# Graph attention stack on 8 cores: x in long runs, weight splitting on GpSimd, first head scale at another place, whole-row scaling, other start and tail orders

## The chip, the cores and the metric

One Trainium2 chip, 8 cores. Each core computes 2 of the 16 batches by the same program, with no exchange between cores. The metric is the device time of the slowest core in microseconds; lower is better.

## The reference

Four pre-norm graph attention layers over x (16, 1024, 128) with one adjacency matrix of 1024 x 1024 (3% ones). Layer 1 has 8 heads and applies its mask after the softmax, so that the entries masked out become a huge negative number.

```python
h = relu(layernorm(x)); x = x + gat0(h)       # softmax of the masked scores
h = relu(layernorm(x)); x = x + heads1(h)     # 8 heads
h = relu(layernorm(x)); x = x + gat2(h)       # as gat0, then elu
h = relu(layernorm(x)); x = x + gat3(h)       # as gat0

# gat0, gat2, gat3:
e = leaky_relu(s_src[:, :, None] + s_dst[:, None, :], 0.2)
out = softmax(where(adj > 0, e, NEG), axis=-1) @ (h @ W)
# heads1, for each head:
att = where(adj > 0, softmax(leaky_relu(s1 + s2)), -9e15)
out_h = sigmoid(att @ (h @ W[head]))
out = sum(out_h * avg_w[head]) + avg_b
```

## The kernel before

The work of a core is 22 "maps" of 1024 x 1024, each in 8 tiles of 128 x 1024: 2 of layer 0, 16 of layer 1 (8 heads of each batch), 2 of layer 2 and 2 of layer 3. VectorE builds a tile as max(row, column) * mask, and TensorE multiplies it with the values (`products`). For a head, ScalarE takes the signs of row minus column, TensorE sums them (`sign_sums`), VectorE makes the denominators from the sums (`head_scale`), SyncE sends them through DRAM to one row on all partitions (`spread_scale`), VectorE scales the head's result (`head_work`), TensorE projects it (`project`), ScalarE takes the tanh, and VectorE adds it to x (`weigh`); this runs one to three maps behind the tiles. `head_scale` of head m-1 and `project` of head m-1 stand at tile 6 of map m, on VectorE and TensorE, and `head_work` of head m-1 stands at tile 3 of map m+1. At the start x comes first, then the adjacency; in the tail, each layer's statistics, turning and values are placed among the products of the map before it. Every engine runs its instructions in the order of the program.

Of the kernel before, what the change touches and what calls it, by code (L numbers as in the profile page):

```python
# [5 lines left out]
FP32 = mybir.dt.float32  # L6
# [53 lines left out]
TURN_AT, VALUES_AT = 4, 5  # L60
# [3 lines left out]
WARM_UP = 76  # L64
# [20 lines left out]
WORK_AT, SCALE_AT, PROJECT_AT = 3, 6, 6  # L85
ROWS = 3
# [37 lines left out]
def gat_stack(nc, x_h, adj_t_h, w_in_h, w_out_h, a_h, avg_w_h, avg_b_h, out_h):  # L124
    with ExitStack() as ctx:
# [136 lines left out]
        x_in = [sem(f"x_in{i}") for i in range(B)]  # L262
# [76 lines left out]
        @block.sync  # L339
        def _(sp):  # L340
            sp.dma_start(x[:, 0], x_h[0].rearrange("(t p) d -> p t d", p=P)).then_inc(x_in[0], 16)

            sp.wait_ge(x_in[0], 16)
            for jt in range(T):
                sp.dma_start(adj_rows[:, jt, :], adj_t_h[jt * P:(jt + 1) * P, :]).then_inc(adj_in[jt], 16)
                if jt == 0:
                    sp.dma_start(x[:, 1], x_h[1].rearrange("(t p) d -> p t d", p=P)).then_inc(x_in[1], 16)
            sp.dma_start(w_out[:, 1:W_HEADS], w_out_h[:, 1:W_HEADS]).then_inc(w_rest_loaded, 16)
            sp.dma_start(w_wide[:, 1:, 0:D], w_in_h[:, 1:W_HEADS, :]).then_inc(w_rest_loaded, 16)
            sp.dma_start(w_out[:, W_HEADS:], w_out_h[:, W_HEADS:]).then_inc(w_out_loaded, 16)  # L350
            sp.dma_start(w_heads[:], w_in_h[:, W_HEADS:, :]).then_inc(heads_loaded, 16)
            sp.dma_start(avg_w[:], avg_w_h).then_inc(heads_loaded, 16)
            sp.dma_start(avg_b[:], avg_b_h).then_inc(heads_loaded, 16)
            def store_row_exps(b):
                sp.wait_ge(row_exps_ready, b + 1)
                sp.dma_start(row_exps_d[b].rearrange("h (t p) -> (h t) p", p=P), head_rows[:]).then_inc(row_exps_out, 16)
                sp.wait_ge(row_exps_out, 16 * (b + 1))

            def spread_row(m):

                b, hd = batch_of(m), head_of(m)
                wait_row_free(sp, m)
                sp.dma_start(r_row[:, m % ROWS, :], row_exps_d[b, hd:hd + 1].to_broadcast([P, N])).then_inc(row_in[m % ROWS], 16)

            def spread_scale(m):

                i = m - FIRST_HEAD
                sp.wait_ge(scale_ready, i + 1)
                for quad in range(QUADS):
                    sp.dma_start(scales_d[i, :, quad * SQ:(quad + 1) * SQ],  # L370
                                 scale_t[quad * SQ:quad * SQ + T, :]).then_inc(scale_out, 16)
                sp.wait_ge(scale_out, 16 * QUADS * (i + 1))
                wait_for(sp, acc_read, 2 * (m - 1))
                row = scales_d[i:i + 1].rearrange("o t p -> o (t p)")
                sp.dma_start(scale_row[:, i % 2, :], row.to_broadcast([P, N])).then_inc(scale_in[i % 2], 16)

            store_row_exps(0)
            spread_row(FIRST_HEAD + 1)
            spread_row(FIRST_HEAD + 2)
            for m in range(FIRST_HEAD, LAST_HEAD + 1):  # L380
                spread_scale(m)
                if m == FIRST_HEAD + 5:
                    store_row_exps(1)
                if m + 3 <= LAST_HEAD:
                    spread_row(m + 3)
            for m in (MAPS - 2, MAPS - 1):
                b = batch_of(m)
                out_v = out_h[b].rearrange("(t p) d -> p t d", p=P)
                for half in range(2):

                    sp.wait_ge(acc_read, 2 * m + half + 1)
                    ts = slice(TH * half, TH * half + TH)
                    sp.dma_start(out_v[:, ts], x[:, b, ts]).then_inc(out_done, 16)
            sp.wait_ge(out_done, 16 * 2 * B)
# [3 lines left out]
        def _(pool):  # L398
# [28 lines left out]
            def add_base(b):  # L427


                pool.wait_ge(acc_read, 2 * (b + 1))  # L430
                pool.wait_ge(centred, 2 * (norm_index(1, b) + 1))
                pool.wait_ge(base_steps, 3)
                nc.gpsimd.tensor_tensor(x[:, b], x[:, b], base1[:].unsqueeze(2).to_broadcast([P, T, D]),
                                        ALU.add).then_inc(base_added, 1)
# [20 lines left out]
            add_base(0)  # L455
            inverse_root(1, 1)
            add_base(1)
# [11 lines left out]
        def _(dve):  # L469
# [22 lines left out]
            def row_stats(layer, b, half):  # L492
                if layer == 0:
                    dve.wait_ge(x_in[b], 16)
# [173 lines left out]
            def head_scale(m):  # L668
# [19 lines left out]
                nc.vector.tensor_scalar(minus_den[:], minus_den[:], -0.5, None, ALU.mult).then_inc(head_recip, 1)  # L688
                dve.wait_ge(head_recip, 2 * i + 1)
# [3 lines left out]
                dve.wait_ge(head_recip, 2 * i + 2)  # L693
# [3 lines left out]
            def head_work(m):  # L697
# [4 lines left out]
                wait_for(dve, projected, 2 * i)  # L702
                for half in range(2):
# [27 lines left out]
            def split_h(b):  # L731

                dve.wait_ge(h_ready, b + 1)

                wait_for(dve, off_done, 2 * b)
                nc.vector.tensor_scalar(h_part[:, 0], h[:, b], H_SCALE, None, ALU.mult).then_inc(part0, 1)
# [37 lines left out]
            def split_weights(b):  # L774

                dve.wait_ge(exps_ready, b + 1)
                nc.vector.tensor_scalar(batch_cols[:, b, MINUS_Q], batch_cols[:, b, Q], -1.0, None, ALU.mult)
                nc.vector.tensor_copy(weights[:, 0], batch_cols[:, b, U])
                nc.vector.tensor_tensor(weights[:, 1], batch_cols[:, b, U], batch_cols[:, b, Q],
                                        ALU.mult).then_inc(weights_ready, 1)  # L780
                dve.wait_ge(weights_ready, b + 1)
                part = weight_part[:, b].rearrange("p t h c w -> p c (t h) w")
                left = weights[:].rearrange("p c t h -> p c (t h)")
                nc.vector.tensor_copy(part[:, :, :, 0], left).then_inc(high_part, 1)
                dve.wait_ge(high_part, b + 1)
                nc.vector.tensor_tensor(left, left, part[:, :, :, 0], ALU.subtract).then_inc(weights_rest, 1)
                dve.wait_ge(weights_rest, b + 1)
                nc.vector.tensor_copy(part[:, :, :, 1], left).then_inc(mid_part, 1)
                dve.wait_ge(mid_part, b + 1)
                nc.vector.tensor_tensor(part[:, :, :, 2], left, part[:, :, :, 1],  # L790
                                        ALU.subtract).then_inc(weights_split, 1)

# [24 lines left out]
            tile(0, 0)  # L817
            moments(0, 1)
            centre(0, 1)
            make_mask(1)  # L820
            make_mask(2)
            tile(0, 1)
            make_mask(3)
            tile(0, 2)
# [18 lines left out]
            tile(1, 4)  # L843
            read_cols(0)
# [6 lines left out]
            for m in range(FIRST_HEAD, LAST_HEAD + 1):  # L851
                for k in range(T):
                    tile(m, k)
                    if m == FIRST_HEAD:
                        if k == 1:
                            split_weights(0)
                        if k == 2:
                            split_h(0)
                        if k == 5:
                            make_base()  # L860
                        if k == T - 1:
                            finish_masked(FIRST_HEAD - 1)
# [12 lines left out]
                    if m == FIRST_HEAD + 6 and k == 2:  # L875
                        split_weights(1)
# [12 lines left out]
                    if k == SCALE_AT and m > FIRST_HEAD:  # L889
# [37 lines left out]
            scale_values(l3_a)  # L927
            finish_group(l2_b, range(EARLY_TARGETS[l2_b]))
            tile(l3_a, 0)
            finish_group(l2_b, range(EARLY_TARGETS[l2_b], T))  # L930
            tile(l3_a, 1)
            tile(l3_a, 2)
            for half in range(2):
                elu(1, half)
                row_stats(3, 1, half)
                if half == 0:
                    tile(l3_a, 3)
# [17 lines left out]
        def _(act):  # L955
# [100 lines left out]

            def head_r_exps(b):
# [14 lines left out]
            def off_copy(b, half):  # L1072
# [3 lines left out]
                                     scale=NEG_BIG / H_SCALE).then_inc(off_ready, 1)  # L1076
# [23 lines left out]
            def tanh(m):  # L1100
# [5 lines left out]
                                     scale=0.5).then_inc(tanh_ready, 2)  # L1106

            def last_head():

                i = HEAD_MAPS - 1  # L1110
                for half in range(2):
# [3 lines left out]
                                         ACT.Tanh, scale=0.5).then_inc(tanh_ready, 1)  # L1115
# [33 lines left out]
            scale_h(0)  # L1149
            for m in range(FIRST_HEAD, LAST_HEAD + 1):  # L1150
# [8 lines left out]
                if m < LAST_HEAD:  # L1159
                    scale_head_values(m + 1)  # L1160
                if m == FIRST_HEAD:
                    off_copy(0, 0)
                    off_copy(0, 1)
                if m == FIRST_HEAD + 2:
                    copy_ht(1, 1)
                    scale_h(1)
                if m == FIRST_HEAD + 4:
# [38 lines left out]
            copy_row(l3_a)  # L1206
            scale_elu(l2_b, range(EARLY_TARGETS[l2_b]), step + 1)
# [3 lines left out]
            copy_mean(l3_a)  # L1211
# [8 lines left out]
        def _(pe):  # L1220
# [401 lines left out]
            for k in range(T):  # L1622
# [5 lines left out]
                if k == VALUES_AT:  # L1628
                    values(l3_a)
                    spread_max(l3_a)  # L1630
                    add_empty(l2_b)
            source_row(l3_a)
            late_products(l2_b)
            mean(l3_a)
# [48 lines left out]
```

## Time and profile before

| what | measured |
|---|---|
| time, median of 3 | 453.12 us (452.93 to 455.25) |
| profiled execution | 451.77 us, span 450.0 us on the slowest core |
| busy: TensorE, VectorE, ScalarE, GpSimd | 424.0, 384.8, 257.7, 65.0 us |
| TensorE busy and its granted clock, 12 to 24 us | 5.37 of 12 us, 1.00 |
| the same, 24 to 36 us | 11.92 of 12 us, 0.86 |
| the same, 90 to 110 us | 16.09 of 20 us, 0.91 |
| the same, 110 to 350 us | 239.87 of 240 us, 1.00 |
| the same, 390 to 410 us | 15.37 of 20 us, 1.00 |
| the same, 410 to 430 us | 19.21 of 20 us, 0.91 |
| VectorE busy, 60 to 75, 75 to 90, 90 to 110 us | 14.79 of 15, 14.83 of 15, 17.81 of 20 us |
| one projection (16 matmuls), at 126.02 us | 1.78 us |
| the signs of the first head, 8 tiles on ScalarE | from 68.56 us, for 8.43 us |
| the first signs' sums on TensorE | from 86.79 us |
| the split of the first weights on VectorE | from 66.23 us to 68.47 us |
| an addition over 128x1024 with the base, on GpSimd | 2.77 us |
| a cast 128x128 on GpSimd, mean of 6 | 918 ns |
| a store of 256 KB of the output, issue to landing | 2.3 us |

Busy time is that of instructions; TensorE's granted clock is the share of its full speed that the throttle let through. The stretches count from the span's start.

### The profile page before, as it was taken

The numbers are of one execution on the slowest core, as the hardware profiler recorded it, in microseconds if no ns is written. First come the engines' busy times: TensorE is split into PE (matmuls) and PEld (weight loads), VectorE is DVE, ScalarE is ACT, GpSimd is POOL, SyncE is SP. The second block draws the span as 40 slices with busy tenths as digits, with TensorE's granted clock in tenths as the row PEclk, the third lists the DMA queues.
The fourth block names the chain that finished last, engine by engine and source line by source line (L and its number), as shares of the span: only waits on it lengthen the run. The fifth ranks groups of instructions, "written<-read, shape, count | busy, mean of one in ns | idle before, by whom it ended". The sixth has DMA issues, their size and how long they took to land.

```text
span 450.0 us, 7098 instructions; the slowest of 8 cores (446.9 to 450.0 us)
## 1 busy us (share of the span) xinstructions
PE 424.0 (94%) x2704; PEld 275.4 (61%) x2704; DVE 384.8 (86%) x702; ACT 257.7 (57%) x408; POOL 65.0 (14%) x66
## 2 busy tenths in 40 slices
PE   7589989996999999999999999999999999987996
PEld 7489973444455455454555545555545488987896
DVE  4759789998989899886897999978989896969694
ACT  2557349393985876766776678668578013333300
POOL 2156202220000000000000200000500002615250
PEclk9989999998999999999999999999999999998999
DMA  4950002003211202113022021120210200000011
GB/s 113 283 204 1 1 28 69 1 0 95 94 37 58 96 1 93 51 47 96 0 95 94 0 96 37 58 93 7 89 48 0 83 12 4 1 1 0 2 48 47
DMA packets 12450, 24.59 MB, mean 55 GB/s; under 512 B 2304, under 2 KB 7168, under 8 KB 12416
## 3 DMA queue, kind: packets, MB, share of 16 engines
q1 hardware_dynamic: 11984, 24.00, 16.6%
q8 instruction: 21, 0.34, 0.3%
q10 hardware_dynamic: 432, 0.14, 0.2%
q14 instruction: 13, 0.11, 0.1%
HBM read 22.95 MB, written 1.18 MB: 54 GB/s over the span
## 4 chain that ended last, share of the span: by engine, by line
PE 69%; DVE 23%; issue 3%; DMA 3%; ACT 2%; SPq 0%; DVEq 0%; ACTq 0%
PE ps L1345 37%; PE ps L1353 15%; DVE tiles L624 10%; PE ps L1466 6%; PE ps L1246 3%; PE ps L1450 2%; PE ps L1429 2%; PE ps L1227 1%; DVE stats L504 1%; DMA x_all<-x_in 1%; DMA scale_row<-scales_d 1%; DVE work_t L712 1%; DVE work_t L709 1%; DVE x_all L650 1%; DVE h L530 1%
## 5 line engine op out<-in xcount | busy, mean ns | idle before, releaser
L1345 PE MATMUL ps<-tiles,v 128*128 128x512 f32 x512 | 229.8, 597 | 1.1 <-DVE tiles L624 1.1
L624 DVE SCALAR_TENSOR_TENSOR tiles<-r_row,batch_cols,mask_gt 128x1024 f32<-128x1024 f32 x127 | 162.2, 1305 | 19.3 <-PE ps L1345 19.1
L1345 PEld LDWEIGHTS ps<-tiles,v 128*128 128x128 f32 x512 | 93.6, 190 | 106.9 <-issue 102.1
L1097 ACT ACTIVATE sign<-r_row,batch_cols 128x1024 bf16<-128x1024 f32 x128 | 136.1, 1137 | 33.3 <-PE ps L1450 30.0
L1353 PE MATMUL ps<-v,tiles 128*128 128x129 f32 x768 | 94.2, 282 | 8.8 <-DVE tiles L624 4.9
L1353 PEld LDWEIGHTS ps<-v,tiles 128*128 128x128 f32 x768 | 90.7, 197 | 11.1 <-DVE tiles L624 5.5
L405 POOL TENSOR_TENSOR rstd<-var_eps,minus_half 128x8 f32<-128x8 f32 x8 | 17.4, 2176 | 243.6 <-DVE var_eps L515 243.6
L1466 PEld LDWEIGHTS ps<-w_heads,work_t 128*128 128x128 f32 x256 | 32.4, 199 | 13.0 <-issue 11.9
L1105 ACT ACTIVATE z<-ps 128x1024 f32<-128x1024 f32 x15 | 15.4, 1024 | 42.1 <-issue 25.0
L1466 PE MATMUL ps<-w_heads,work_t 128*128 128x128 f32 x256 | 33.5, 284 | 4.5 <-DVE work_t L712 4.2
L1085 ACT ACTIVATE v<-h,batch_cols 128x128 f32<-128x128 f32 x120 | 36.5, 390 | 0.0
L624 DVE SCALAR_TENSOR_TENSOR tiles<-r_row,q,mask_gt 128x1024 f32<-128x1024 f32 x28 | 35.8, 1306 | 0.0
L963 ACT ACTIVATE h_t<-ps 128x512 f32<-128x512 f32 x16 | 8.8, 592 | 36.6 <-PE ps L1227 36.6
L709 DVE TENSOR_TENSOR work_t<-ps,scale_row 128x512 f32<-128x512 f32 x32 | 21.9, 683 | 1.9 <-DMA scale_row<-scales_d 1.9
L712 DVE TENSOR_TENSOR work_t<-work_t,off 128x512 f32<-128x512 f32 x32 | 22.4, 699 | 1.1
L720 DVE SCALAR_TENSOR_TENSOR x_all<-z,half_w,x_all 128x1024 f32<-128x1024 f32 x15 | 19.2, 1279 | 1.3 <-ACT z L1105 1.2
L417 POOL CAST mean_high<-mean_rows 128x128 bf16<-128x128 f32 x6 | 5.5, 918 | 95.3 <-ACT mean_rows L984 95.3
L1450 PEld LDWEIGHTS ps<-sign,weight_part 128*6 128x6 bf16 x512 | 10.9, 85 | 11.9 <-issue 10.6
L624 DVE SCALAR_TENSOR_TENSOR tiles<-r_row,q,mask_ne 128x1024 f32<-128x1024 f32 x14 | 17.7, 1301 | 0.0
L504 DVE BATCH_NORM_STATS2 stats<-x_all 128x6 f32<-128x128 f32 x64 | 13.4, 278 | 4.4 <-DMA x_all<-x_in 4.0
L1450 PE MATMUL ps<-sign,weight_part 128*6 128x256 bf16 x512 | 16.7, 273 | 0.0
L1429 PE MATMUL ps<-mask_off,h_part 128*128 128x512 bf16 x64 | 14.5, 379 | 0.0
(149 smaller groups left out, 330.8 us busy)
## 6 DMA issues: line engine op xcount, KB each, us to landing
scale_row<-scales_d SPq DMA_DIRECT2D x16, 512.0 KB, 4.2
r_row<-row_exps_d SPq DMA_DIRECT2D x15, 512.0 KB, 5.2
tiles<-adj_t_in SPq DMA_DIRECT2D x8, 512.0 KB, 11.9
x_all<-x_in SPq DMA_DIRECT2D x2, 512.0 KB, 8.3
scales_d<-scale_t SPq DMA_DIRECT2D x64, 1.0 KB
out<-x_all SPq DMA_DIRECT2D x4, 256.0 KB, 2.3
off<-w_out_in SPq DMA_DIRECT2D x1, 512.0 KB, 11.4
w_heads<-w_in_in SPq DMA_DIRECT2D x1, 512.0 KB, 8.9
```

Of the source, the lines that this page charges most:

```text
L504: last = nc.vector.bn_stats(stats[:, it, :], x[:, b, it, :])
L624: nc.vector.scalar_tensor_tensor(tiles[:, k, :], r_row[:, m % ROWS, :], q_j, mask[:, k, :], ALU.max, ALU.mult).then_inc(tile_ready, 1)
L709: nc.vector.tensor_tensor(work_t[:, ns], acc_t(m, half), scale_row[:, i % 2, ns], ALU.mult).then_inc(acc_read, 1)
L712: nc.vector.tensor_tensor(work_t[:, ns], work_t[:, ns], off_t[:, b, ns], ALU.add).then_inc(work_ready, 1)
L720: nc.vector.scalar_tensor_tensor(x[:, b], z[:], half_w[:, head_of(m):head_of(m) + 1], x[:, b], ALU.mult, ALU.add).then_inc(x_done, 1)
L1085: last = nc.scalar.activation(v[:, par, jt, 0:D], h[:, b, jt, :], ACT.Copy, scale=batch_cols[:, b, U, jt, hd:hd + 1])
L1097: nc.scalar.activation(sign[:, k, :], r_row[:, m % ROWS, :], ACT.Sign, bias=batch_cols[:, b, MINUS_Q, k, hd:hd + 1]).then_inc(sign_ready, 1)
L1345: last = nc.tensor.matmul(acc_t(m, half), v[:, m % 2, k, 0:D], tiles[:, k, half * HALF:(half + 1) * HALF], start=(k == 0), stop=(k == T - 1))
L1353: last = nc.tensor.matmul(acc(m, it, 0, V1), tiles[:, k, it * P:(it + 1) * P], v[:, m % 2, k, 0:V1], start=new_bank, stop=(k == T - 1), sk ...
L1429: last = nc.tensor.matmul(off_ps(b, half), h_part[:, part, jt, :], mask_off[:, jt, half * HALF:(half + 1) * HALF], start=(jt == 0 and part ...
L1450: last = nc.tensor.matmul(sums_ps[lo:lo + 6].rearrange("p (t n) -> p t n", n=SQ), weight_part[:, b, k, hd].rearrange("p c w -> p (c w)"), ...
L1466: last = nc.tensor.matmul(aux_a[:, it // TH, (it % TH) * D:(it % TH + 1) * D], work_t[:, it * P:(it + 1) * P], w_heads[:, hd, :], start=Tr ...
```

## The change

- The host lays x out as (batch, partition, tile, feature), so that a partition's share of a batch is one run of 4 KB; the output is laid out alike. The first batch of x is loaded in two halves with a semaphore each; the second batch follows the second piece of the adjacency. TensorE's warm-up is 56 matmuls, not 76.
- VectorE builds tile 1 of map 0 before the statistics of the second batch.
- `split_weights` moves from VectorE to GpSimd, `add_base` from GpSimd to ScalarE, and the first half of `split_h` (`first_part`) from VectorE to ScalarE.
- `head_scale` of the first head stands at tile 3 of the next map, not at tile 6. Its factor -0.5 goes into ScalarE's scales.
- `head_work` handles a row of 1024 by two instructions, not by four of 512 (the last head keeps the halves).
- In the tail, the turning, values, source row and mean of the first map of layer 3 stand at other places on TensorE, and `finish_group` and the first tiles change their order on VectorE.

```diff
-TURN_AT, VALUES_AT = 4, 5
-WARM_UP = 76
+TURN_AT = 5
+WARM_UP = 56
...
 WORK_AT, SCALE_AT, PROJECT_AT = 3, 6, 6
+FIRST_SCALE_AT = 3
 ROWS = 3
...
-        x_in = [sem(f"x_in{i}") for i in range(B)]
+        x_in, x_in_rest = [sem(f"x_in{i}") for i in range(B)], sem("x_in_rest")
...
         def _(sp):
-            sp.dma_start(x[:, 0], x_h[0].rearrange("(t p) d -> p t d", p=P)).then_inc(x_in[0], 16)
-            sp.wait_ge(x_in[0], 16)
+            sp.dma_start(x[:, 0, 0:TH], x_h[0, :, 0:TH]).then_inc(x_in[0], 16)
+            sp.dma_start(x[:, 0, TH:], x_h[0, :, TH:]).then_inc(x_in_rest, 16)
+            sp.wait_ge(x_in_rest, 16)
             for jt in range(T):
                 sp.dma_start(adj_rows[:, jt, :], adj_t_h[jt * P:(jt + 1) * P, :]).then_inc(adj_in[jt], 16)
-                if jt == 0:
-                    sp.dma_start(x[:, 1], x_h[1].rearrange("(t p) d -> p t d", p=P)).then_inc(x_in[1], 16)
+                if jt == 1:
+                    sp.dma_start(x[:, 1], x_h[1]).then_inc(x_in[1], 16)
             sp.dma_start(w_out[:, 1:W_HEADS], w_out_h[:, 1:W_HEADS]).then_inc(w_rest_loaded, 16)
...
                 b = batch_of(m)
-                out_v = out_h[b].rearrange("(t p) d -> p t d", p=P)
                 for half in range(2):
...
                     ts = slice(TH * half, TH * half + TH)
-                    sp.dma_start(out_v[:, ts], x[:, b, ts]).then_inc(out_done, 16)
+                    sp.dma_start(out_h[b, :, ts], x[:, b, ts]).then_inc(out_done, 16)
             sp.wait_ge(out_done, 16 * 2 * B)
...
-            def add_base(b):
-                pool.wait_ge(acc_read, 2 * (b + 1))
-                pool.wait_ge(centred, 2 * (norm_index(1, b) + 1))
-                pool.wait_ge(base_steps, 3)
-                nc.gpsimd.tensor_tensor(x[:, b], x[:, b], base1[:].unsqueeze(2).to_broadcast([P, T, D]),
-                                        ALU.add).then_inc(base_added, 1)
+            def split_weights(b):
+                pool.wait_ge(exps_ready, b + 1)
+                wait_for(pool, weights_split, b)
+                nc.gpsimd.tensor_scalar(batch_cols[:, b, MINUS_Q], batch_cols[:, b, Q], -1.0, None, ALU.mult)
+                nc.gpsimd.tensor_copy(weights[:, 0], batch_cols[:, b, U])
+                nc.gpsimd.tensor_tensor(weights[:, 1], batch_cols[:, b, U], batch_cols[:, b, Q],
+                                        ALU.mult).then_inc(weights_ready, 1)
+                pool.wait_ge(weights_ready, b + 1)
+                part = weight_part[:, b].rearrange("p t h c w -> p c (t h) w")
+                left = weights[:].rearrange("p c t h -> p c (t h)")
+                nc.gpsimd.tensor_copy(part[:, :, :, 0], left).then_inc(high_part, 1)
+                pool.wait_ge(high_part, b + 1)
+                nc.gpsimd.tensor_tensor(left, left, part[:, :, :, 0], ALU.subtract).then_inc(weights_rest, 1)
+                pool.wait_ge(weights_rest, b + 1)
+                nc.gpsimd.tensor_copy(part[:, :, :, 1], left).then_inc(mid_part, 1)
+                pool.wait_ge(mid_part, b + 1)
+                nc.gpsimd.tensor_tensor(part[:, :, :, 2], left, part[:, :, :, 1],
+                                        ALU.subtract).then_inc(weights_split, 1)
...
             inverse_root(1, 0)
-            add_base(0)
+            split_weights(0)
             inverse_root(1, 1)
-            add_base(1)
+            split_weights(1)
             inverse_root(2, 0)
...
                 if layer == 0:
-                    dve.wait_ge(x_in[b], 16)
+                    dve.wait_ge(x_in_rest if b == 0 and half == 1 else x_in[b], 16)
                 elif layer == 1:
...
                 dve.wait_ge(head_den, i + 1)
-                nc.vector.tensor_scalar(minus_den[:], minus_den[:], -0.5, None, ALU.mult).then_inc(head_recip, 1)
-                dve.wait_ge(head_recip, 2 * i + 1)
                 if i == 0:
...
                 nc.vector.reciprocal(scale[:, 0:T], minus_den[:]).then_inc(head_recip, 1)
-                dve.wait_ge(head_recip, 2 * i + 2)
+                dve.wait_ge(head_recip, i + 1)
                 wait_for(dve, scale_out, 16 * QUADS * i)
...
                 wait_for(dve, projected, 2 * i)
+                if m not in EARLY_TARGETS:
+                    dve.wait_ge(tile_used, T * (m + 1))
+                    both = work_t[:].rearrange("p (a n) -> p a n", a=2)
+                    nc.vector.tensor_tensor(both, ps[:, 2 * (m % 2):2 * (m % 2) + 2, :], halves(scale_row[:, i % 2, :]),
+                                            ALU.mult).then_inc(acc_read, 2)
+                    dve.wait_ge(acc_read, 2 * m + 2)
+                    nc.vector.tensor_tensor(work_t[:], work_t[:], off_t[:, b], ALU.add).then_inc(work_ready, 2)
+                    return
                 for half in range(2):
...
             def split_h(b):
-                dve.wait_ge(h_ready, b + 1)
-                wait_for(dve, off_done, 2 * b)
-                nc.vector.tensor_scalar(h_part[:, 0], h[:, b], H_SCALE, None, ALU.mult).then_inc(part0, 1)
                 dve.wait_ge(part0, b + 1)
...
                 nc.vector.tensor_scalar(args[:, 1:3], args[:, 1:3], -SHIFT, None, ALU.add).then_inc(head_args, 1)
-            def split_weights(b):
...
             def make_selects():
...
             tile(0, 0)
+            make_mask(1)
+            tile(0, 1)
             moments(0, 1)
             centre(0, 1)
-            make_mask(1)
             make_mask(2)
-            tile(0, 1)
+            tile(0, 2)
             make_mask(3)
-            tile(0, 2)
             make_mask(4)
...
             tile(1, 4)
+            make_base()
             read_cols(0)
...
                     if m == FIRST_HEAD:
-                        if k == 1:
-                            split_weights(0)
                         if k == 2:
                             split_h(0)
-                        if k == 5:
-                            make_base()
                         if k == T - 1:
...
                         split_h(1)
-                    if m == FIRST_HEAD + 6 and k == 2:
-                        split_weights(1)
                     if m == FIRST_HEAD + H + 2 and k == 4:
...
                         head_work(m - 2)
-                    if k == SCALE_AT and m > FIRST_HEAD:
+                    if k == (FIRST_SCALE_AT if m == FIRST_HEAD + 1 else SCALE_AT) and m > FIRST_HEAD:
                         head_scale(m - 1)
...
             scale_values(l3_a)
+            tile(l3_a, 0)
             finish_group(l2_b, range(EARLY_TARGETS[l2_b]))
-            tile(l3_a, 0)
-            finish_group(l2_b, range(EARLY_TARGETS[l2_b], T))
             tile(l3_a, 1)
             tile(l3_a, 2)
+            finish_group(l2_b, range(EARLY_TARGETS[l2_b], T))
+            tile(l3_a, 3)
             for half in range(2):
...
                 row_stats(3, 1, half)
-                if half == 0:
-                    tile(l3_a, 3)
             row_moments(3, 1)
...
                 last.then_inc(h_ready, 1)
+            def first_part(b):
+                act.wait_ge(h_ready, b + 1)
+                wait_for(act, off_done, 2 * b)
+                nc.scalar.activation(h_part[:, 0], h[:, b], ACT.Copy, scale=H_SCALE).then_inc(part0, 1)
+            def add_base(b):
+                act.wait_ge(acc_read, 2 * (b + 1))
+                act.wait_ge(stats_done, 2 * (norm_index(1, b) + 1))
+                act.wait_ge(centred, 2 * (norm_index(1, b) + 1))
+                act.wait_ge(base_steps, 3)
+                nc.scalar.activation(x[:, b], x[:, b], ACT.Identity, bias=base1[:]).then_inc(base_added, 1)
             def head_r_exps(b):
...
                 nc.scalar.activation(off_t[:, b, half * HALF:(half + 1) * HALF], off_ps(b, half), ACT.Copy,
-                                     scale=NEG_BIG / H_SCALE).then_inc(off_ready, 1)
+                                     scale=-0.5 * NEG_BIG / H_SCALE).then_inc(off_ready, 1)
             def scale_head_values(m):
...
                 nc.scalar.activation(z[:].rearrange("p (a t) d -> p a (t d)", a=2), aux_a, ACT.Tanh,
-                                     scale=0.5).then_inc(tanh_ready, 2)
+                                     scale=-1.0).then_inc(tanh_ready, 2)
             def last_head():
...
                     nc.scalar.activation(z[:, TH * half:TH * half + TH, :].rearrange("p t d -> p (t d)"), aux_a[:, half, :],
-                                         ACT.Tanh, scale=0.5).then_inc(tanh_ready, 1)
+                                         ACT.Tanh, scale=-1.0).then_inc(tanh_ready, 1)
             act.dma_start(a_cols[:], a_h).then_inc(w_loaded, 16)
...
             scale_h(0)
+            first_part(0)
             for m in range(FIRST_HEAD, LAST_HEAD + 1):
...
                     scale_head_values(m + 1)
+                if m in (FIRST_HEAD + 1, FIRST_HEAD + 4):
+                    add_base((m - FIRST_HEAD) // 3)
                 if m == FIRST_HEAD:
...
                     scale_h(1)
+                if m == FIRST_HEAD + 3:
+                    first_part(1)
                 if m == FIRST_HEAD + 4:
...
             copy_row(l3_a)
+            copy_mean(l3_a)
             scale_elu(l2_b, range(EARLY_TARGETS[l2_b]), step + 1)
...
             elu_exp_half(l2_b, 1)
-            copy_mean(l3_a)
             copy_ht(3, 1)
...
                     turn(3, 0)
-                if k == VALUES_AT:
                     values(l3_a)
                     spread_max(l3_a)
+                if k == TURN_AT + 1:
+                    source_row(l3_a)
+                    mean(l3_a)
                     add_empty(l2_b)
-            source_row(l3_a)
             late_products(l2_b)
-            mean(l3_a)
             for k in range(T):
...
-    x_all = np.asarray(x)
+    x_all = np.asarray(x).reshape(BATCHES, T, P, D).transpose(0, 2, 1, 3)
     per_core = [{"x_in": np.ascontiguousarray(x_all[c * B:(c + 1) * B]), **shared} for c in range(CORES)]
...
-    out = nc.dram_tensor("out", (B, N, D), FP32, kind="ExternalOutput").ap()
+    out = nc.dram_tensor("out", (B, P, T, D), FP32, kind="ExternalOutput").ap()
     gat_stack(nc, *aps, out)
     r = run_bass_kernel_spmd(nc, per_core, core_ids=list(range(CORES)))
-    return np.concatenate([r.results[c]["out"] for c in range(CORES)], axis=0)
+    out_all = np.concatenate([r.results[c]["out"] for c in range(CORES)], axis=0)
+    return np.ascontiguousarray(out_all.transpose(0, 2, 1, 3).reshape(BATCHES, N, D))
```

## Rows read from the trace of the kernel before

**Rows 1.** The chain that ended last: start us, us, what.

```profile
0.73 5.60 DMA x_all<-x_in
...
23.69 3.20 PE ps L1353 x16
...
28.26 1.79 PE ps L1353 x16
...
106.85 3.38 PE ps L1466 x16
...
409.22 9.02 PE ps L1353 x64
```

**Rows 2.** TensorE's waits: line, waited for, us in total, times, longest us.

```profile
PE ps L1353 <- DVE tiles L624: 4.9, 2, 4.1
PE ps L1466 <- DVE work_t L712: 4.2, 2, 3.9
PE ps L1353 <- ACT mean_rows L984: 2.9, 1, 2.9
```

More of the change, by code:

```diff
@@ L772, in head_exponents @@
                 nc.vector.tensor_scalar(args[:, 1:3], args[:, 1:3], -SHIFT, None, ALU.add).then_inc(head_args, 1)
-            def split_weights(b):
[L776 to L791, printed above, removed]
             def make_selects():
```

## The prediction

> TensorE bounds the kernel from 110 to 350 us (239.87 of 240 us busy), and what the change takes off VectorE there brings nothing. The change acts where TensorE waits: at the start, before the first projection and in the tail.
>
> Start: x lands 5.60 us after its issue [rows 1]. In 4 KB runs and halves I expect the statistics to begin about 2 us sooner (an estimate from the 256 KB store, 2.3 us), and the adjacency with them. Tile 1 is built before the second batch's statistics, so most of the 4.1 us wait for it should go [rows 2], but later masks still wait for their transfers; I count 2 us. The 16 matmuls behind that wait took 3.20 us instead of 1.79 [rows 1], at a clock of 0.86; I count 1 us. Together 5 us.
>
> First head: TensorE waits 3.9 us for the scaled row [rows 2], which waited for the scale's trip through memory. The scale now leaves about 5 us sooner, and VectorE, busy without a break from 60 to 90 us, loses 3 us of work before it. The wait goes, and with it the slow clock behind it, 3.38 us against 1.78 for a projection [rows 1]. Together 5 us. The split on GpSimd costs more (918 ns for a cast against VectorE's 0.38), but the signs that need it end some 9 us before TensorE sums them, so that is hidden.
>
> Tail: the wait of 2.9 us for the mean goes [rows 2], and the 64 matmuls behind it, 9.02 us, would take 7.2 at the pace of 1.79 for 16 [rows 1]. Most of it is given back, since the next turning waits for VectorE's chain of elu and statistics, which starts later now but drops interleaved work; I count 2.5 us. The output's longer runs give 0.5 us.
>
> Sum: 5 + 5 + 2.5 + 0.5 = 13 us, so 440 us.
>
> The strongest way to the other side: GpSimd's split takes over 15 us beside a busy VectorE, ScalarE's signs, values and added work slip behind TensorE, and later statistics in the tail add their own delay, which ends at 456 us.
>
> Predicted 440 us, range 434 to 446; chances: faster 0.95, within half a per cent 0.03, slower 0.02.

## The result and the profile after

The changed kernel takes 440.94 us (median of 4 runs, 439.44 to 441.92) against 454.14 us for the kernel before on the same chip: ratio 0.9707, 95% interval 0.9664 to 0.975. The profiled execution took 441.92 us; the spans of its cores go from 435.1 to 440.1 us. They lie further apart than before (446.9 to 450.0 us), and that matters below.

The page of the slowest core, first the span line, then the busy tenths of TensorE and its granted clock in 40 slices:

```profile
span 440.1 us, 7032 instructions; the slowest of 8 cores (435.1 to 440.1 us)
...
PE   7789989999999999999999999999999899999896
...
PEclk9889899999999999999999999999999999999999
```

The chain that ended last, on the same core (start us, us, what), where it answers to [rows 1]:

```profile
1.17 4.52 DMA x_all<-x_in
...
24.96 3.62 PE ps L1361 x16
...
101.77 2.02 PE ps L1474 x16
```

TensorE's waits on the same core, which answer to [rows 2]:

```profile
PE ps L1235 <- DVE h L542: 3.0, 3, 1.7
...
PE ps L1361 <- DVE tiles L636: 1.8, 2, 1.0
PE ps L1474 <- DVE work_t L719: 1.3, 1, 1.3
```

TensorE is now at 9 tenths or more in all slices but those of the start and the tail; the granted clock is under 0.9 in three slices, at 11 to 33 us and at 44 to 55 us. The wait of 3.9 us for the first scaled row and that of 2.9 us for the mean are gone. The wait of 4.1 us for tile 1 is down to 1.0 us. The longest that is new is one of 1.7 us for centred rows, in the tail. But 16 matmuls behind a short wait still took 3.62 us on this core: the lower clock at the start has stayed, and a second stretch of it has come, of which more below.

To see where the time went, I cut the program at landmarks on TensorE: A, the turning of layer 1's first batch; B, the first projection; C and D, the turnings of layer 3's first and second batch. The table has the median of the 8 cores in the profiled execution of each kernel. The last column is the whole stretch from A to the end. It is worked out core by core, so the medians of the parts need not add up to it.

| kernel | start to A (range) | A to B | B to C | C to D | D to end | A to end |
|---|---|---|---|---|---|---|
| before | 52.24 (51.50 to 53.22) | 53.49 | 288.62 | 21.59 | 31.92 | 395.82 |
| after | 49.76 (47.26 to 52.29) | 49.48 | 287.03 | 19.66 | 31.66 | 387.84 |

From A to the end all cores after lie between 387.8 and 388.0 us, and before they lay between 395.3 and 398.0 us: there every core gains, 8.0 us by the median. Before A the mean core gains 2.7 us (52.28 to 49.62), but the slowest only 0.9 us, and it is the slowest that the metric takes. On the slowest core of each execution A comes at 52.12 and at 52.29 us: there the whole gain of 9.9 us lies behind A.

From B to C the gain is 1.6 us, and it is the clock's: before, the first projection, behind a wait, took 2.4 to 3.4 us on all eight cores, and after, without a wait, 2.02 us. On the one core before that took 2.39 us for it, B to C is 287.03 us, as after.

Of the executions of the kernels below, two (467.36 us in the row "the start", 488.40 us in the row "the tail orders") had one die at a lower clock and are left out of the medians.

### The profile page after: what moved, and what is told of

It reads as the page before. It is cut to its first block, busy times and chain, and to the rows that moved or that the text cites. A ratio compares the mean times of both kernels' runs of the same rounds, so it can differ in the third digit from the quotient of the medians.

```text
span 440.1 us, 7032 instructions; the slowest of 8 cores (435.1 to 440.1 us)
## 1 busy us (share of the span) xinstructions
PE 423.2 (96%) x2684; PEld 274.2 (62%) x2684; DVE 372.2 (85%) x640; ACT 261.5 (59%) x412; POOL 74.3 (17%) x78
## 4 chain that ended last, share of the span: by engine, by line
PE 83%; DVE 10%; DMA 2%; issue 2%; ACT 1%; DVEq 0%; SPq 0%; ACTq 0%
PE ps L1353 49%; PE ps L1361 14%; PE ps L1474 7%; DVE tiles L636 4%; PE ps L1458 3%; PE ps L1437 3%; PE ps L1254 2%; DMA tiles<-adj_t_in 1%; PE ps L1286 1%; DVE stats L516 1%; DMA x_all<-x_in 1%; PE ps L1235 1%; DVE x_all L678 1%; DVE work L676 1%; DVE h L542 1%
## 5 line engine op out<-in xcount | busy, mean ns | idle before, releaser
L636 DVE SCALAR_TENSOR_TENSOR tiles<-r_row,batch_cols,mask_gt 128x1024 f32<-128x1024 f32 x127 | 159.6, 1285 | 26.0 <-PE ps L1353 26.0
L1474 PEld LDWEIGHTS ps<-w_heads,work_t 128*128 128x128 f32 x256 | 30.8, 192 | 9.5 <-issue 9.5
L1108 ACT ACTIVATE z<-ps 128x1024 f32<-128x1024 f32 x15 | 15.4, 1024 | 35.8 <-issue 24.2
L1474 PE MATMUL ps<-w_heads,work_t 128*128 128x128 f32 x256 | 31.4, 276 | 1.4 <-DVE work_t L719 1.3
L719 DVE TENSOR_TENSOR work_t<-work_t,off 128x1024 f32<-128x1024 f32 x15 | 18.4, 1228 | 1.9 <-DVE work_t L716 0.5
L716 DVE TENSOR_TENSOR work_t<-ps,scale_row 128x1024 f32<-128x1024 f32 x15 | 18.3, 1219 | 0.0
## 6 DMA issues: line engine op xcount, KB each, us to landing
tiles<-adj_t_in SPq DMA_DIRECT2D x8, 512.0 KB, 12.6
```

The lines of the kernel that those rows point to most:

```text
L636: nc.vector.scalar_tensor_tensor(tiles[:, k, :], r_row[:, m % ROWS, :], q_j, mask[:, k, :], ALU.max, ALU.mult).then_inc(tile_ready, 1)
L716: nc.vector.tensor_tensor(both, ps[:, 2 * (m % 2):2 * (m % 2) + 2, :], halves(scale_row[:, i % 2, :]), ALU.mult).then_inc(acc_read, 2)
L719: nc.vector.tensor_tensor(work_t[:], work_t[:], off_t[:, b], ALU.add).then_inc(work_ready, 2)
L1474: last = nc.tensor.matmul(aux_a[:, it // TH, (it % TH) * D:(it % TH + 1) * D], work_t[:, it * P:(it + 1) * P], w_heads[:, hd, :], start=Tr ...
```

## The experiments

Six kernels ran, each the changed kernel with one part of the change undone. The same landmarks (medians of 8 cores, us):

| undone | time | ratio to before (95%) | start to A | A to B | B to C | C to D | A to end |
|---|---|---|---|---|---|---|---|
| nothing (after) | 440.94 | 0.9707 (0.9664 to 0.975) | 49.76 | 49.48 | 287.03 | 19.66 | 387.84 |
| place of the first scale | 441.42 | 0.9725 (0.9677 to 0.9773) | 49.64 | 49.20 | 286.95 | 19.66 | 387.51 |
| all works moved off VectorE and GpSimd | 447.04 | 0.9862 (0.9825 to 0.9899) | 50.12 | 53.68 | 288.20 | 19.65 | 393.82 |
| the base's addition alone | 443.55 | 0.9792 (0.9757 to 0.9826) | 49.32 | 52.20 | 286.74 | 19.66 | 390.31 |
| the weights' split alone | 443.00 | 0.9783 (0.9742 to 0.9825) | 50.23 | 50.22 | 286.92 | 19.65 | 389.17 |
| the start | 443.18 | 0.9776 (0.9733 to 0.982) | 52.61 | 49.48 | 287.03 | 19.65 | 387.88 |
| the tail orders | 444.76 | 0.9807 (0.9763 to 0.9851) | 49.09 | 49.48 | 287.02 | 23.25 | 391.36 |

The runs were made in three groups, with 453.0 to 454.1 us for the kernel before in each. Taken against the kernel before of its own group, each loss comes out 0.7 to 1.1 us larger than by the times alone. The stretches are free of that difference, and of what the cores lost before A.

### The place of the first scale

```diff
-FIRST_SCALE_AT = 3
+FIRST_SCALE_AT = 6
```

> The changed kernel with the first head_scale back at tile 6. Measured by the stretch on TensorE from the turning of layer 1's first batch (before 52.28 us, after 52.45 us from the start) to the turning of its second batch, 64.8 us before and 58.2 us after. Theory A, the place of the first scale is the cause: the row of scales comes 3 to 5 us later again, the stretch grows to 62 or 63 us and the time to 445 us. Theory B, the work taken off VectorE is the cause, since VectorE now gets to the scaling at about 99 us whatever the row does and the row would be there at 99.5 us: the stretch stays within 58.2 to 59 us and the time at 441 to 442 us.

Measured: 441.42 us, and 387.51 us from A to the end, not more than with the new place. VectorE's timeline of the slowest core of this kernel, where A is at 53.10 us (start us, us, instruction, idle before it), shows why:

```profile
92.24 0.21 DVE L705 STREAM_TRANSPOSE scale_t<-scale 128x32 f32<-128x32 f32 x1
92.38 6.03 DVE L636 SCALAR_TENSOR_TENSOR tiles<-r_row,batch_cols,mask_gt 128x1024 f32<-128x1024 f32 x5
99.33 1.22 DVE L716 TENSOR_TENSOR work_t<-ps,scale_row 128x1024 f32<-128x1024 f32 x1 [0.92 <-issue]
```

The same in the changed kernel, where A is at 52.29 us on the slowest core:

```profile
86.60 0.21 DVE L685 TENSOR_REDUCE totals<-ps 128x16 f32<-128x48 f32 x1 [1.48 <-PE ps L1458]
...
88.21 0.21 DVE L705 STREAM_TRANSPOSE scale_t<-scale 128x32 f32<-128x32 f32 x1
...
99.08 1.22 DVE L716 TENSOR_TENSOR work_t<-ps,scale_row 128x1024 f32<-128x1024 f32 x1
```

Counted from A, the scales left 39.1 us behind it and not 35.9 us, 3.2 us later, and the scaling began 46.2 us behind it and not 46.8 us, 0.6 us sooner. Behind the scales VectorE has tiles to build, five here and eight in the changed kernel, and the row's trip is hidden behind them but for 0.92 us. In exchange VectorE does not wait 1.48 us for the sums ahead of `head_scale`, as it does in the changed kernel. Theory A falls: on seven of the eight cores the new place gave nothing. On the eighth, core 3, the row came later still:

```profile
94.45 1.22 DVE L716 TENSOR_TENSOR work_t<-ps,scale_row 128x1024 f32<-128x1024 f32 x1 [1.89 <-issue]
```

There TensorE waited 0.54 us for the scaled row, and A to the end took 388.25 us. This core had been the first to reach A (47.25 us), so that it did not set the time.

### All moved works back

```diff
@@ GpSimd @@
-            split_weights(0)
+            add_base(0)
...
-            split_weights(1)
+            add_base(1)
@@ VectorE @@
+                nc.vector.tensor_scalar(h_part[:, 0], h[:, b], H_SCALE, None, ALU.mult).then_inc(part0, 1)
...
-            make_base()
             read_cols(0)
...
+                        if k == 1:
+                            split_weights(0)
                         if k == 2:
                             split_h(0)
+                        if k == 5:
+                            make_base()
...
+                    if m == FIRST_HEAD + 6 and k == 2:
+                        split_weights(1)
@@ ScalarE @@
-            first_part(0)
...
-                if m in (FIRST_HEAD + 1, FIRST_HEAD + 4):
-                    add_base((m - FIRST_HEAD) // 3)
...
-                if m == FIRST_HEAD + 3:
-                    first_part(1)
```

> The changed kernel with the split of the weights, the base's three small steps and the first part of h back in VectorE's maps of the first heads, and the addition of the base back on GpSimd; the first scale stays at tile 3. Theory A (place of the scale): the stretch between the two turnings of layer 1 stays near 58 to 59 us and the time near 441 to 442 us. Theory B (VectorE's work): VectorE reaches the first scaling about 3 us later, TensorE waits for it, and the stretch grows to 61 or 62 us; time 444 to 445 us.

Measured: 447.04 us, 6.1 us more than the changed kernel; A to B 53.68 us, as long as before (53.49), although the scale stays early. Theory B holds, and its price was set too low (444 to 445 us). VectorE begins the scaling 51.0 us behind A instead of 46.8 us, 4.2 us later, which is what A to B grew by. The works that left this stretch of VectorE are 3.4 us by its own instructions (2.24 for the split, 0.7 for the first part, 0.5 for the base's steps). The rest is in VectorE's and GpSimd's timeline of the kernel before, which the prediction had not looked at for this:

```profile
75.35 4.11 DVE L624 SCALAR_TENSOR_TENSOR tiles<-r_row,batch_cols,mask_gt 128x1024 f32<-128x1024 f32 x2
75.60 2.77 POOL L433 TENSOR_TENSOR x_all<-x_all,base 128x1024 f32<-128x1024 f32 x1 [22.70 <-DVE base L490]
...
91.39 4.11 DVE L624 SCALAR_TENSOR_TENSOR tiles<-r_row,batch_cols,mask_gt 128x1024 f32<-128x1024 f32 x2
91.61 2.81 POOL L433 TENSOR_TENSOR x_all<-x_all,base 128x1024 f32<-128x1024 f32 x1 [3.42 <-issue]
```

and in the durations of all tiles of the heads (ns, shortest/median/longest), of the kernel before and then of the changed one:

```profile
L624 DVE SCALAR_TENSOR_TENSOR tiles<-r_row,batch_cols,mask_gt x127: 1242/1279/2916, 65.0 to 345.3; 128x1024 f32<-128x1024 f32 x127
```

```profile
L636 DVE SCALAR_TENSOR_TENSOR tiles<-r_row,batch_cols,mask_gt x127: 1243/1280/1514, 65.3 to 338.3; 128x1024 f32<-128x1024 f32 x127
```

Two tiles take 2.47 us elsewhere and 4.11 us beside an addition on GpSimd: one of the two lasts 2.92 us, not 1.28. After, no tile lasts over 1.51 us. So it seems that the addition on GpSimd, off every chain, held VectorE for 1.64 us, twice; the next experiment tests it.

That A to B is here as long as before doesn't make the place of the scale worthless beside these works. Before, VectorE waited 0.3 to 1.9 us for the row on seven of eight cores (0.67 us by the median), and here on none. In exchange the scaling of a whole row makes the projection start 2.69 us behind the start of the scaling and not 1.56 us. A kernel with the works back and the scale late was not run.

### The base's addition alone back on GpSimd

```diff
@@ GpSimd @@
             split_weights(0)
+            add_base(0)
             inverse_root(1, 1)
+            add_base(1)
             split_weights(1)
@@ ScalarE @@
-                if m in (FIRST_HEAD + 1, FIRST_HEAD + 4):
-                    add_base((m - FIRST_HEAD) // 3)
```

> The changed kernel with one thing of before: the addition of the base to x is on GpSimd again, not on ScalarE. No instruction of VectorE changes. Theory C (GpSimd holds VectorE): in the kernel before, the tile that VectorE built beside each of the two additions took 2.92 us, not 1.28, so each addition costs VectorE 1.6 us. VectorE had 1.5 us of slack ahead of the first scaling, so the stretch from the first turning of layer 1 to the end grows from 387.8 us by at least 1.6 us, to 389.5 to 391, and the time to 443 to 444 us. Theory D (only VectorE's own instructions count): GpSimd is off the path, nothing changes, 441 us.

Measured: 443.55 us (443.36 to 443.62), and 390.2 to 390.5 us from A to the end on every core: 2.5 us more, with no instruction of VectorE changed. Timeline, tile durations and TensorE's waits of this kernel:

```profile
90.79 10.09 DVE L647 SCALAR_TENSOR_TENSOR tiles<-r_row,batch_cols,mask_gt 128x1024 f32<-128x1024 f32 x7
91.00 2.81 POOL L454 TENSOR_TENSOR x_all<-x_all,base 128x1024 f32<-128x1024 f32 x1 [6.11 <-issue]
```

```profile
L647 DVE SCALAR_TENSOR_TENSOR tiles<-r_row,batch_cols,mask_gt x127: 1243/1280/2916, 64.3 to 340.0; 128x1024 f32<-128x1024 f32 x127
```

```profile
PE ps L1475 <- DVE work_t L730: 3.0, 2, 1.8
...
PE ps L1354 <- DVE tiles L647: 0.8, 1, 0.8
```

The same seven tiles in the changed kernel:

```profile
90.71 8.46 DVE L636 SCALAR_TENSOR_TENSOR tiles<-r_row,batch_cols,mask_gt 128x1024 f32<-128x1024 f32 x7
```

The seven tiles take 10.09 us beside the addition and 8.46 us without it, 1.63 us more. TensorE waits 1.8 us for the first scaled row again, and 0.8 us for a tile that the other addition had held; together 2.6 us, which is the loss. VectorE begins the scaling 49.5 us behind A, 2.7 us later: of the first 1.64 us, 0.56 us went into its wait for the sums (0.92 us, not 1.48), and of the second nothing. Theory C holds. The Trainium skill's page "GPSIMD Engine Reference", section "1. Specifications", says that GpSimd's interfaces to the on-chip memory are shared with VectorE, with contention where a VectorE instruction has two inputs there; the tile (row and mask) has two, and its 2.92 us agree.

### The weights' split alone back on VectorE

```diff
@@ GpSimd @@
-            split_weights(0)
...
-            split_weights(1)
@@ VectorE @@
+                        if k == 1:
+                            split_weights(0)
...
+                    if m == FIRST_HEAD + 6 and k == 2:
+                        split_weights(1)
```

> The changed kernel with one thing of before: the split of the weights is on VectorE again, 2.24 us of its time after tile 1 of the first head. Theory C: 1.5 us of it goes into the wait for the sums that VectorE now has ahead of the first head_scale, and the stretch from the first turning of layer 1 to the end grows by 0.7 to 1 us only, to 388.5 or 389 us; time 441.5 to 442 us. Theory D: the split is the largest of the moved works and costs all of its 2.2 us and the slower clock behind the wait that it opens, 3 us or more: 444 us.

Measured: 443.00 us, between the two forecasts, so the time alone doesn't decide. The stretches do: A to B is 50.22 us, 0.74 us more, near what theory C had. But the way there is another than that of theory C, which put 1.5 us into VectorE's wait for the sums. On the slowest core, TensorE's first tiles of the head and VectorE's wait for the sums:

```profile
70.71 1.98 PE L1354 MATMUL ps<-tiles,v 128*128 128x512 f32 x4 [0.34 <-DVE tiles L614]
```

```profile
85.98 0.21 DVE L663 TENSOR_REDUCE totals<-ps 128x16 f32<-128x48 f32 x1 [0.92 <-PE ps L1459]
```

The wait is still 0.92 us long, so only 0.56 us went into it: TensorE had itself waited for a tile, and its sums came 0.74 us later, counted from A. The seven instructions held VectorE from 65.04 to 66.99 us, 1.95 us. VectorE came to the sums only 1.3 us later, so the other 0.65 us are what GpSimd's split costs VectorE in the changed kernel (an estimate by difference; the second part of h, beside it, lasts 1.52 us there and 1.21 us here). 1.3 us less 0.56 us is the 0.74 us. On four cores A to the end is 388.4 or 388.5 us (0.6 us more, as theory C had it); on the other four it is 389.8 to 390.2 us. The further 1.6 us there lies behind landmark D, where TensorE runs at its lower level for some microseconds; the chain of such a core:

```profile
409.14 3.61 PE ps L1255 x16
```

and of one at full clock:

```profile
407.39 2.04 PE ps L1255 x16
```

The wait ahead of this turning (1.7 us for the centred rows) stands in the changed kernel too, where the clock did not fall. Why it fell here on half of the cores isn't settled.

### The start

```diff
-WARM_UP = 56
+WARM_UP = 76
...
-            sp.dma_start(x[:, 0, 0:TH], x_h[0, :, 0:TH]).then_inc(x_in[0], 16)
-            sp.dma_start(x[:, 0, TH:], x_h[0, :, TH:]).then_inc(x_in_rest, 16)
+            sp.dma_start(x[:, 0], x_h[0].rearrange("(t p) d -> p t d", p=P)).then_inc(x_in[0], 16)
...
-            make_mask(1)
-            tile(0, 1)
             moments(0, 1)
             centre(0, 1)
+            make_mask(1)
             make_mask(2)
+            tile(0, 1)
+            make_mask(3)
             tile(0, 2)
-            make_mask(3)
...
-    x_all = np.asarray(x).reshape(BATCHES, T, P, D).transpose(0, 2, 1, 3)
+    x_all = np.asarray(x)
```

> The changed kernel with the start of before: x in its old layout and in one load, the second batch of x behind the first piece of the adjacency, 76 warm-up matmuls, and the second batch's statistics ahead of tile 1 (the output keeps its new layout). If the start is worth the 5 us that were forecast, the time is 446 us. If it is worth what the two traces show, the first turning of layer 1 comes at 51.7 to 53.4 us on all cores, against 47.4 to 52.5 after, the mean core loses 2.6 us, and the slowest core, which sets the time, only 1 to 2 us: 442 to 443.5 us.

Measured: 443.18 us (442.84 to 443.41), 2.2 us more; A comes at 51.16 to 53.21 us (mean 52.30), and behind A nothing changes by the median (387.88 us). On cores 1 and 2 that stretch is 389.3 and 389.4 us, with the clock lower behind D; they had reached A first and did not set the time. The start is worth about half of the 5 us that were forecast. The chain of this kernel begins like that of before:

```profile
0.73 5.36 DMA x_all<-x_in
```

### The tail orders

```diff
-TURN_AT = 5
+TURN_AT, VALUES_AT = 4, 5
...
-            tile(l3_a, 0)
             finish_group(l2_b, range(EARLY_TARGETS[l2_b]))
+            tile(l3_a, 0)
+            finish_group(l2_b, range(EARLY_TARGETS[l2_b], T))
             tile(l3_a, 1)
             tile(l3_a, 2)
-            finish_group(l2_b, range(EARLY_TARGETS[l2_b], T))
-            tile(l3_a, 3)
...
@@ ScalarE @@
-            copy_mean(l3_a)
...
             elu_exp_half(l2_b, 1)
+            copy_mean(l3_a)
@@ TensorE @@
-                if k == TURN_AT + 1:
-                    source_row(l3_a)
-                    mean(l3_a)
-                    add_empty(l2_b)
+                if k == VALUES_AT:
+                    values(l3_a)
+                    spread_max(l3_a)
+                    add_empty(l2_b)
+            source_row(l3_a)
             late_products(l2_b)
+            mean(l3_a)
```

> The changed kernel with the tail orders of before. If the tail's new order is what shortens the end, the stretch from the turning of layer 3's first batch to that of its second grows from 19.7 us to 21.6 us on cores at full clock and to 23.2 us where the clock falls to its lower level behind TensorE's wait for the mean (as before on the slowest core), and the time is 443 to 444.5 us. If the gain behind the first heads was rather whole-row scaling and the store in long runs, the time stays at 441 us.

Measured: 444.76 us, 3.8 us more. C to D is 21.6 us on two cores and 23.2 to 23.3 us on six, against 19.66 us. The wait and the chain behind it, on the slowest core of this kernel:

```profile
PE ps L1362 <- ACT mean_rows L974: 2.9, 1, 2.9
```

```profile
402.47 9.03 PE ps L1362 x64
```

Core 1 of the kernel before ran the same 64 matmuls behind the same wait at full clock:

```profile
408.61 7.38 PE ps L1353 x64
```

So the order gives 2 us by the work and the waits, and 1.6 us more where the clock falls behind the wait.

## Why the sum was right and two of its steps were not

The forecast was 440 us and the time 440.94 us. Three terms were off by more than the sum was, so that the sum came out right by luck.

**The main cause of the gain is the work that left VectorE and GpSimd ahead of the first projection.** With these works put back, and the first scale left at its new place, the kernel took 447.04 us instead of 440.94 us, and TensorE's stretch from the turning of layer 1's first batch to its first projection grew from 49.48 us to 53.68 us, about the length that it had before the change (53.49 us). VectorE set the pace there before the change, busy for 14.79 of 15, 14.83 of 15 and 17.81 of 20 us from 60 to 110 us. The slow clock behind TensorE's wait went with the wait, as forecast: the first projection took 2.4 to 3.4 us before and 2.02 us after, and behind its start 1.6 us were gained.

**Step that failed: that the scale, leaving about 5 us sooner, takes the wait of 3.9 us for the scaled row away.** The prediction took the transfer at its word, since it was the last thing that the wait of VectorE ended on. Counted from layer 1's first turning, the scales left at 35.9 us instead of 45.1 us, 9.2 us sooner. With the first scale put back to its old place alone, they left 3.2 us later and the kernel took 441.42 us (439.68 to 442.39), a difference within the scatter of its own runs; from layer 1's first turning to the end it was 387.51 us against 387.84 us. VectorE had tiles to build in either case, and began the scaling 45.6 to 46.5 us behind that turning on seven of eight cores, where with the new place it was 46.8 us. On the eighth the row came late, and TensorE waited 0.54 us. What counted was how early VectorE got there. The forecast's second reason, the work taken off VectorE, was the right one, and its 3 us were too small: with the works put back, VectorE began the scaling 4.2 us later. What the place alone is worth while these works stand on VectorE was not measured: before, VectorE waited 0.3 to 1.9 us for the row on seven of eight cores, and with the works back and the scale early on none.

**What it missed there: an addition on GpSimd held VectorE.** The addition of the base to x, 128x1024 on GpSimd for 2.8 us, stood on no chain. Beside it, one tile of VectorE lasted 2.92 us instead of 1.28 us, and there were two such additions. With this addition alone put back on GpSimd, and no instruction of VectorE changed, the kernel took 443.55 us, 2.6 us more; from layer 1's first turning to the end it was 2.5 us more, on every core alike. With the split of the weights alone back on VectorE, which it held for 1.95 us, the first projection came only 0.74 us later: 0.56 us went into VectorE's wait for the sums, and about 0.65 us (an estimate by difference) is what the split on GpSimd costs VectorE by longer instructions beside it. That kernel took 443.0 us, of which 1.6 us on half of the cores was a fall of TensorE's clock near the end that isn't explained. So the 5 us that the forecast gave to the first heads measured 6 us, for another reason than its first.

**Step that failed: 5 us at the start.** x did come sooner (on the slowest cores the first statistics began at 3.73 us, not 6.35 us, and ended at 6.6 us, not 8.0 us), and the wait of 4.1 us for tile 1 became 1.0 us. The term took all of it as gain, on every core. With the old start alone put back, the kernel took 443.18 us, so the start is worth 2.2 us. The cores now leave it between 47.26 and 52.29 us, where before they left between 51.50 and 53.22 us. The best gains about the 5 us, and the slowest next to nothing. On the slowest, the second half of x landed at 5.69 us, so that the statistics ended at 6.6 us where those of core 1 ended at 5.6 us, and the lower clock stayed: its 16 matmuls at 24.96 us took 3.62 us, and those of core 1, the first to leave, took 2.05 us, behind the same wait of 1.0 us:

```profile
23.12 2.05 PE L1361 MATMUL ps<-v,tiles 128*128 128x129 f32 x16 [1.00 <-DVE tiles L636]
```

The granted clock was 0.86 from 24 to 36 us on the slowest core, before and after, and 1.00 from 24 to 48 us on core 1 after. So the 1 us that the forecast counted for the clock did not come where it counted.

As much again was lost where no wait stands. The 48 matmuls ahead of layer 1's first turning, on the slowest core after and then on core 1:

```profile
45.21 7.25 PE L1361 MATMUL ps<-v,tiles 128*128 128x129 f32 x48
```

```profile
41.82 5.61 PE L1361 MATMUL ps<-v,tiles 128*128 128x129 f32 x48
```

They took 7.25 us on five of eight cores after, and on three of eight before. TensorE was busy without a break ahead of them, with 20 matmuls of 2 columns in the last 2.15 us. Of the 5.0 us between the two cores at that turning, 1.6 us are these 48 matmuls, 1.6 us the 16 above, and 1.8 us were there before either: x landed later there, and a wait for a row of ScalarE was 0.8 us longer (2.02 us, not 1.19 us).

The Trainium skill's page "TensorE: Matmul & The Clock Gate", section "What's actually happening", names two states, 1.2 and 2.4 GHz, set by how busy the engine has been of late; the 3.62 us for 16 matmuls, against 1.79 us for 16 at full clock in the kernel before (at 28.26 us), agree with the two levels.

**The tail was set too low.** The forecast gave 2.5 us to the new orders: the wait of 2.9 us for the mean and 1.8 us of slow clock behind it, less what is given back. With the old orders alone put back, the kernel took 444.76 us, 3.8 us more. The sign of each part was right: the wait for the mean went, the slow clock behind it went, and part was given back (TensorE now waits 1.7 us for VectorE's centred rows at the next turning). The mis-sized part is what is given back, 2.2 us in the forecast. Between layer 3's two turnings it is 19.66 us now, with the old orders 21.6 us on two cores and 23.2 to 23.3 us on six. On those six 3.6 us are gained of the 4.7 us, so about 1.1 us were given back. It is less than the new wait of 1.7 us because another wait shrank: the first of the two turnings now stands behind 12 more matmuls, and TensorE waits 0.26 us ahead of it, not 1.58 us. The store in longer runs was given 0.5 us, and 0.3 us are seen: from the last turning to the end, 31.92 us before and 31.66 us after; it was not undone alone.

**Where TensorE is the bound, taking work off VectorE brought nothing, as forecast, and one part cost something.** From the first projection to layer 3's first turning it is 287.03 us after, and it was 287.03 us before on the core that had lost least by the clock there. Scaling a whole row by two instructions makes the first half of the projection wait for both. Near the last head, TensorE waited 0.30 us before the change and 1.26 us after it. TensorE's timeline before, then VectorE's and TensorE's after:

```profile
356.13 2.06 PE L1466 MATMUL ps<-w_heads,work_t 128*128 128x128 f32 x13 [0.30 <-DVE work_t L712]
```

```profile
347.46 1.23 DVE L716 TENSOR_TENSOR work_t<-ps,scale_row 128x1024 f32<-128x1024 f32 x1
...
348.79 1.23 DVE L719 TENSOR_TENSOR work_t<-work_t,off 128x1024 f32<-128x1024 f32 x1
...
350.16 2.02 PE L1474 MATMUL ps<-w_heads,work_t 128*128 128x128 f32 x16 [1.26 <-DVE work_t L719]
```

From the start of the scaling to that of the projection it is 2.70 us (347.46 to 350.16), and before it was 1.56 us (354.57 to 356.13). That is the cost of about 1 us; it is read from the traces, and the halves were not put back alone. Whether it reaches the end isn't shown: with the old tail orders put back, the stretch up to layer 3's first turning is 287.02 us too, and TensorE waits there for VectorE's centred rows, 1.58 us on the slowest core and 1.31 us in the kernel before.

**The way to the other side, a split on GpSimd of over 15 us that holds up ScalarE, did not come.** GpSimd took 7.9 us for the first split and finished it at 68.6 us, where VectorE had finished it at 68.47 us, and the signs began at 68.67 us, against 68.56 us.

The terms by what undoing each part cost: 2.2 for the start, 6.1 for the works that moved, 0.5 or nothing for the scale's place, 3.8 for the tail. They add to 12.1 to 12.6 us of the 13.2 us measured, while the forecast had 5, 5 and 3. Taken against the kernel before of the same group, each of the four is 0.7 us larger, so they are good to about 1 us. The start was about 2.8 us too high, and the first heads and the tail too low by about 1 us each, so that the errors cancelled, by luck.

## What to carry to other kernels

When an engine's wait ends on a transfer, ask when the engine would have come to that point without the transfer, and which engine decides that; here it would have been 1.9 us earlier on the slowest core and 0.7 us by the median, and once the engine's other work was gone, sending the data 3.2 us sooner was worth nothing on seven of eight cores. Look at the longest instruction of a group beside its median: a tile of 2.92 us among 1.28 us showed what an idle-looking engine cost its neighbour. And where the slowest of 8 cores is the metric, a gain at the start that depends on when transfers land is to be counted by the core that gets the least of it.

## What the runs showed of the hardware that was not expected

- A GpSimd addition over 128x1024 (2.8 us) lengthened one VectorE instruction with two inputs from 1.28 to 2.92 us; the small steps of the split on GpSimd lengthened a tile by at most 0.23 us (1.51 us) and the second part of h by 0.3 us (1.52 us, not 1.21 or 1.22).
- Behind one and the same wait, TensorE's clock fell on some cores of an execution and not on others: behind the 2.9 us wait for the mean on six of eight cores with the old tail, behind one of 1.0 us at the start on two cores (3.62 and 3.59 us for 16 matmuls), and behind 1.7 us near the end on four of eight with the split back on VectorE. It also fell where TensorE had not waited but had run 20 matmuls of 2 columns: the 48 matmuls behind them took 7.25 us on five of eight cores and 5.61 us on three. Each of these falls cost about 1.6 us.
- The cores parted by 5 us within the first 53 us and kept that distance to the end: the stretch behind it was the same to 0.2 us on all eight.
